# 64-token window attention on one core: values ahead of the rotation, turn ahead of the lengths

## What was changed

The plan's steps within one pair are put in another order. The values of the pair two back stand right behind the scores, ahead of the rotation; the heads' copy stays behind the exponentials. The turn of the last pair stands ahead of the length, the scaling, the weighing and the value projection, where it stood behind them. No step is added, removed or altered.

```diff
                 if j < len(pairs):
                     lane, i, hp = pairs[j]
                     add("w_scores", c=lane, i=i, hp=hp)
-                if r < C * lane_items:
-                    rotate(r)
-                if j < len(pairs):
-                    add("w_exps", c=lane, i=i, hp=hp)
                 if 2 <= j <= len(pairs) + 1:
                     lane, i, hp = pairs[j - 2]
                     if i == 0:
                         held = add("w_values", c=lane, i=i, hp=hp, u=first + j - 2)
                     else:
                         add("w_values_on", c=lane, i=i, hp=hp, u=first + j - 2, tile=held)
-                        add("w_heads", c=lane, hp=hp, tile=held)
+                if r < C * lane_items:
+                    rotate(r)
+                if j < len(pairs):
+                    lane, i, hp = pairs[j]
+                    add("w_exps", c=lane, i=i, hp=hp)
+                if 2 <= j <= len(pairs) + 1 and pairs[j - 2][1]:
+                    lane, i, hp = pairs[j - 2]
+                    add("w_heads", c=lane, hp=hp, tile=held)
+                if 1 <= j <= len(pairs):
+                    lane, i, hp = pairs[j - 1]
+                    add("w_turn", c=lane, i=i, hp=hp)
                 if r < C * lane_items:
                     length(r)
                 if lane_items <= r - 2 < C * lane_items:
...
                     add("w_weigh", c=lane, i=i, hp=hp)
                 if c + 1 < C and at in (3, 4, 5, 6):
                     add("w_value", c=c + 1, i=at - 3)
-                if 1 <= j <= len(pairs):
-                    lane, i, hp = pairs[j - 1]
-                    add("w_turn", c=lane, i=i, hp=hp)
                 if c and at == 2:
                     add("w_out", c=c - 1)
```

## What the kernel has to compute

```python
def _layer(x, wqkv, qs, ksc, wo, lg, lb, w1, b1, w2, b2):
    h = shift_token(x)
    q, k, v = jnp.split(h @ wqkv, 3, axis=-1)       # then to heads
    q = l2norm(q) * qs
    k = l2norm(k) * ksc
    q, k = rotary_xpos(q, k)
    o = local_attention(q, k, v)
    x = x + o @ wo
    h = shift_token(x)
    mu = h.mean(-1, keepdims=True)
    var = h.var(-1, keepdims=True)
    h = (h - mu) / jnp.sqrt(var + 1e-05) * lg + lb
    a, g = jnp.split(h @ w1 + b1, 2, axis=-1)
    return x + (a * jax.nn.gelu(g, approximate=False)) @ w2 + b2

def local_attention(q, k, v):
    ...
    sim = jnp.einsum('bhwid,bhwjd->bhwij', bq, bk)
    mask = (i < j) | (i > j + WINDOW) | (j == -1)
    sim = jnp.where(mask, -jnp.finfo(sim.dtype).max, sim)
    attn = jax.nn.softmax(sim, axis=-1)
    out = jnp.einsum('bhwij,bhwjd->bhwid', attn, bv)
```

## Baseline

| | |
|---|---|
| median of 3 runs | 2844.01 us |
| the profiled execution's own time (span) | 2831.8 us |
| PE busy | 2659.5 us (94%) |
| ScalarE (ACT) busy | 1858.8 us (66%) |
| VectorE (DVE) busy | 1939.5 us (68%) |
| GpSimd (POOL) busy | 1051.8 us (37%) |
| PE in the chain that ended last | 73% |
| 1840 to 1900 us, pairs with rotations: PE, ACT, DVE, POOL busy | 59.50, 46.63, 43.00, 32.75 us, granted clock 1.00 |
| 1900 to 1960 us, mostly pairs without rotations: PE, ACT, DVE, POOL busy | 51.70, 39.18, 33.04, 25.52 us, granted clock 0.97 |

### Profiler output for the unedited kernel

How to read it: one execution, slowest core, us unless ns; L and a number is a source line. 1 busy time by engine, 2 the same in 40 slices (tenths; PEclk the granted TensorE clock), 3 DMA queues, 4 the chain that set the end, 5 groups by cost and what they waited for, 6 DMA issues and landing times.

```text
span 2831.8 us, 63348 instructions
## 1 busy us (share of the span) xinstructions
PE 2659.5 (94%) x24036; PEld 1812.7 (64%) x24036; DVE 1939.5 (68%) x5616; ACT 1858.8 (66%) x4392; POOL 1051.8 (37%) x876
## 2 busy tenths in 40 slices
PE   8999999999999998899999998998898998998998
PEld 5666656548888885588888885455455563553554
DVE  5555646488788786788888886774675326764774
ACT  5666766626676673478787876776776515875875
POOL 2323323313333330355555552553454013552551
PEclk8999999999999998999999999999999999999999
DMA  1010000000000001000000002210210002111210
GB/s 56 1 43 1 13 1 9 5 9 2 3 2 2 2 2 50 30 2 2 2 2 2 2 2 92 62 45 7 61 49 20 24 1 69 47 30 30 49 42 16
DMA packets 35280, 63.13 MB, mean 22 GB/s; under 512 B 11526, under 2 KB 15654, under 8 KB 33830
## 3 DMA queue, kind: packets, MB, share of 16 engines
q1 hardware_dynamic: 34982, 59.07, 7.5%
HBM read 23.48 MB, written 1.15 MB: 9 GB/s over the span
## 4 chain that ended last, share of the span: by engine, by line
PE 73%; DVE 11%; ACT 7%; issue 3%; SPq 2%; POOL 1%; DMA 1%; DVEq 0%; ACTq 0%; POOLq 0%
PE bank L804 63%; PE bank L1033 5%; PE bank L1153 3%; SPq L770 2%; PE bank L880 1%; ACT low L1364 1%; DVE low L1708 1%; DVE low L1686 1%; ACT work L1400 1%; ACT work L1303 1%; DVE halves L1701 1%; DMA work<-work 1%; DVE work L1588 1%; ACT squared L1275 1%; ACT bank L1279 1%
## 5 line engine op out<-in xcount | busy, mean ns | idle before, releaser
L1271 ACT ACTIVATE low<-bank 128x512 f32<-128x512 f32 (+3 forms) x512 | 427.8, 946 | 0.0
L804 PE MATMUL bank<-table_keys,halves 128*128 128x512 f32 (+3 forms) x1536 | 418.0, 380 | 1.1 <-ACT low L1364 1.0
L804 PE MATMUL bank<-work 128*64 128x128 f32 (+6 forms) x4480 | 364.2, 290 | 39.7 <-DVE work L1795 20.7
L804 PEld LDWEIGHTS bank<-work 128*64 128x64 f32 (+3 forms) x4480 | 265.0, 144 | 211.5 <-issue 147.5
L1364 ACT ACTIVATE low<-bank,low 128x512 f32<-128x512 f32 (+23 forms) x384 | 227.2, 592 | 248.9 <-DVE low L1708 245.4
L1708 DVE TENSOR_REDUCE low<-bank 128x1 f32<-128x512 f32 (+22 forms) x512 | 286.4, 569 | 96.2 <-PE bank L804 91.3
L1898 POOL TENSOR_TENSOR halves<-squared,const 128x512 fp32r<-128x512 f32 x128 | 137.0, 1070 | 510.7 <-PE bank L804 510.7
L1271 ACT ACTIVATE work<-bank 128x512 f32<-128x512 f32 (+4 forms) x389 | 199.5, 538 | 151.2 <-PE bank L804 76.9
L804 PEld LDWEIGHTS bank<-table_keys,halves 128*128 128x128 f32 x1536 | 243.6, 190 | 47.6 <-issue 13.3
L1400 ACT ACTIVATE work<-work 128x192 f32<-128x192 f32 (+1 forms) x512 | 218.7, 431 | 38.2 <-DVE work L1788 38.2
L1947 POOL TENSOR_TENSOR work<-work 128x768 f32<-128x768 f32 x128 | 187.7, 1466 | 135.2 <-DVE work L1799 135.2
(11 more groups left out here) (201 smaller groups left out, 5707.3 us busy)
## 6 DMA issues: line engine op xcount, KB each, us to landing
work<-work SPq DMA_DIRECT2D x512, 64.0 KB, 2.0
slot<-in_wW SPq DMA_DIRECT2D x4, 1605.5 KB, 6.7
slot<-in_wA SPq DMA_DIRECT2D x4, 837.0 KB, 6.4
table_low<-embv_padded SPq DMA_DIRECT2D x2, 1536.0 KB, 6.3
table<-in_dft SPq DMA_DIRECT2D x1, 3072.0 KB, 11.8
slot<-in_wE SPq DMA_DIRECT2D x2, 584.0 KB, 3.7
const<-in_const SPq DMA_DIRECT2D x1, 1094.5 KB, 5.2
squared<-in_x SPq DMA_DIRECT2D x4, 256.0 KB, 6.2
```

Of the source, the lines that this page charges most:

```text
L804: return pe.matmul(o, l, r, start=start, stop=stop)
L1271: return act.activation(dst, src, ACT.Identity)
```

## On the chip

The kernel now needs 0.93% more time.

The changed kernel takes 2867.15 us, the median of 4 runs (2861.25 to 2876.29), against 2845.38 us: 1.0093 times the time before, with an interval of 1.0070 to 1.0116. It is slower by about 0.9%, 22 us by the medians. One of the four runs before took 3706.33 us and stands apart from the others (2837.87 to 2846.75); the ratio leaves it out, and without it the median before is 2844.01 us.

The account below looks back on a forecast made before the run. TensorE was taken to set the pace at 4.82 us a pair; a new 5.36 us ring would lose about 0.5 us in each of 40 bare pairs, some 20 us at most, perhaps 14 net: 2858 us, range 2845 to 2871.

Parts of the forecast that it names:

- TensorE sets the pace where queries and keys are still rotated: In pairs with rotations, TensorE's matmuls run nearly back to back, two pairs in 9.64 us, 4.82 us each.
- a ring of 5.36 us on average: Per rotated pair: values wait for ScalarE's copy, rotation for values; one round 5.36 us against 4.82, about 0.5 us lost.
- 0.57 and 0.48 were counted: ScalarE's copies in the ring: turn copy 0.57 us, heads 0.48 in every second pair, so 0.24.
- The 0.2 us for handoffs: In the ring's sum, handoffs estimated at 0.2 us together.
- pairs with a value or output projection cover the ring: Pairs also carrying such a projection have enough TensorE work, about 1 us or more, to cover the ring's loss.
- the ring costs 14 us net in the others: Bare pairs with a rotation, 40 in all, lose some 20 us at most, perhaps 14 net after earlier copies.
- the last lane, which has no rotations, keeps its order where it matters: In the last lane TensorE's and ScalarE's orders stay, ScalarE's turn copy is wanted too; little gain expected there.
- 39.7 us of idle time ahead of the values are the ceiling of any gain: Idle time ahead of value matmuls in four layers, 20.7 us put down to VectorE's copy; little gain expected of it.

## Looking back

### Why it came out slower, and by more than forecast

The main cause is the values' place. The value matmuls of the pair two back were moved from behind the rotation's projection to ahead of it, and they need the copies of the last turn. With the turn alone moved, the kernel takes 2843.10 us, no different from before; with the values moved too it takes 2867.15. TensorE now waits ahead of the values for ScalarE, 0.67 to 0.82 us in four of the 24 pairs of a layer that have a rotation. All such waits among these pairs come to about 13 us in four layers; before they were 2.6, and with the turn alone moved there are none. What ScalarE does last before them depends on TensorE's own rotation, which stands behind the values: rotation, square, exponentials, heads and turn copy, values, rotation. The 24 pairs took 19.1 us more in four layers than with the turn alone moved. About 6 of these lie at a layer's start, in the first three rounds from rotation to rotation, which differ by 5.1 us between two traces of the kernel before as well.

- That TensorE sets the pace where queries and keys are still rotated, so that nothing was to be gained there: right in the main. TensorE was busy for 59.50 of 60 us there, and the 24 pairs of a layer went from 132.3 to 136.2 us. Yet with the turn alone moved they got shorter by 0.9 to 1.9 us a layer: the turn fills part of the wait ahead of the length.
- That the new order closes a ring of 5.36 us on average, against 4.82 us of TensorE's work a pair: right in kind, and near in size. A round in the trace takes 5.32 us, of the kind that has the heads' copy in it; the sum had 5.6 for that kind (5.36 is its mean with 5.12) and was a little long: the two copies took 0.85 us together, where 0.57 and 0.48 were counted. The 0.2 us for handoffs stood on no row; the trace has 0.03 from the rotation's end to the square and 0.25 from the copy's end to the values. Only rounds with the heads' copy lead to the long waits; elsewhere they are 0.21 us at most.
- That pairs with a value or output projection cover the ring, and that the ring costs 14 us net in the others: right for the covered ones and near for the others. Counted from rotation to rotation, the 36 rounds with neither grew by 15.8 to 21.0 us in four layers (by two traces of the kernel before), and the 56 others got shorter by 0.4 to 1.8. Without a layer's first three rounds, which vary most, the 24 that are left of the 36 grew by 12.6 us, 0.53 each, where 0.5 was forecast. All 24 pairs together grew by 11.7 to 15.5 us.
- That the last lane, which has no rotations, keeps its order where it matters, and so adds nothing to the loss: this is the step that failed. TensorE's and ScalarE's orders are indeed the same there, but VectorE's is not: its copy of the turn moved ahead of the scaling and the reciprocal. At the lane's start, where the last two rotated projections are still scaled, turn, copy, scaling, reciprocal, weighing and next turn became a second chain (3.89 us from turn to turn), and the turns there wait about 14 us for GpSimd in place of 3. This stretch grew by 14.2 us in four layers, all of it in the lane's first three pairs; further on nothing changed. 2.2 of the 14.2 lie in the third layer, where eight transposes (1.97 us for 1.09) and the output projection (4.92 for 3.60) ran at a granted clock of 0.66. Only ScalarE's copy had been followed.
- That 39.7 us of idle time ahead of the values are the ceiling of any gain, and little of it comes back: the figure was that of a group with other matmuls in it; the values alone had 30.2 us. It did not come back. VectorE's share of the waits ahead of the values fell from 20.7 to 5.1 us, and ScalarE's copy, wanted at the same point, rose from 8.4 to 30.9.
- Not in the sum at all: the drains behind a layer's last pair, 6.7 to 9.2 us longer in the trace, with the same 16.5 us of idle time in them. TensorE's granted clock was 0.65 in a stretch where it had been 0.84, and the output projection took 5.76 us in place of 3.70. The kernel before has the same slow drain in one of eight layers in two traces (17.6 us), and over whole runs both kernels have the same granted clock, 0.974 on average (4 runs after, 19 before). So much of this is the choice of the execution that was traced.

The measured time lay inside the range of 2845 to 2871 us, and the direction was the one forecast; the loss of 22 us by the medians was taken for 14.

How much the last lane and the drains each add to the time stays open. With VectorE's copy moved in the last lane alone the trace has 8.8 us more in its pairs, and the time is the same as before within 5 us; but these runs had a higher granted clock, 0.978 against 0.974 on average, which by the spread of the kernel before is worth some 10 us (an estimate: its runs at 0.977 took 2834 to 2838 us, those at 0.970 took 2852 to 2857). So these runs agree with a real loss in the last lane at an equal clock; why the clock was higher is not shown.

The Trainium skill, page "Trainium Architecture — The Big Picture", section "Inside one NeuronCore", says that each engine runs its own stream of instructions and that only semaphores tie them together; by that rule a plan's reordering has to be costed once for each engine, and the trace agrees: the same move left TensorE's order in the last lane as it was and changed VectorE's, whose copy at 1925.36 us now stands ahead of the reciprocal at 1926.57. The Trainium skill, page "TensorE: Matmul & The Clock Gate", Part 1, says that the array is throttled by default and that activity releases it; the trace agrees, with eight transposes at 1.97 us behind idle time and at 1.09 in a full stretch. It is not so behind every wait: in the third layer of the kernel before they took 1.09 us behind a wait of 2.54.

### What to carry to other kernels

A consumer that is moved ahead of independent work loses what hid its producers; look for a ring, in which the work that now waits is also the work that starts the producer, and sum one round against the busiest engine's work. When a plan orders all engines at once, walk through the move on every engine and in every stretch, the one without the filler work too. What two moves cost together isn't the sum of what they cost alone: the values alone cost 4.2%, with the turn 0.9%, and the turn alone nothing. And an equal time is no proof that a wait is gone: look at the granted clock of the runs as well.

### What the runs showed of the hardware that was not expected

A layer's drain in one and the same kernel takes 13.5 to 17.6 us, with the same waits in it, of which the longest is 2.54 us. In the third layer it took 13.5 us in one execution, with a granted clock of 1.00 in its last 10 us and 3.70 us for the output projection's eight matmuls, and 17.6 in another, with 0.53 and 6.48. With four such drains this is a spread of several us that no order of work explains, of the size of the effects looked for here. It shows in whole runs: the kernel before took 2834 to 2838 us at a mean granted clock of 0.977 and 2852 to 2857 at 0.970.
